# A chunk's sum folded from four lanes to two on GpSimd before VectorE adds to it

**Trace summary.** The page is one execution under the profiler, slowest core; times in us unless marked ns, Lnnn a source line. Parts: engine busy times, 40 slices in busy tenths (PEclk is TensorE's granted clock), DMA queues, the critical chain, the costliest instruction groups (busy, mean ns, idle before and its releaser), DMA issues.

```text
span 1392.7 us, 26056 instructions
## 1 busy us (share of the span) xinstructions
PE 1333.9 (96%) x5620; PEld 988.4 (71%) x5620; DVE 1062.2 (76%) x2978; ACT 811.8 (58%) x2805; POOL 1017.8 (73%) x870
## 2 busy tenths in 40 slices
PE   1889999999999999999999999999999999999998
PEld 1566777777677776777677776777777777777677
DVE  2578888888788888888787888887788887666563
ACT  1456666666566666666666666666666665555462
POOL 7788888787788778787787787878778786643341
PEclk9999999999999999999999999999999999999998
DMA  6531222222222222222222222222222222120000
GB/s 168 190 98 46 64 65 68 69 51 63 61 47 56 65 67 59 55 65 58 45 61 67 67 53 59 60 49 54 66 67 60 53 65 49 45 59 8 3 2 1
DMA packets 132158, 83.72 MB, mean 60 GB/s; under 512 B 93871, under 2 KB 99247, under 8 KB 131776
## 3 DMA queue, kind: packets, MB, share of 16 engines
q1 hardware_dynamic: 121792, 79.89, 21.2%
q0 software_dynamic: 10240, 2.64, 2.4%
HBM read 75.91 MB, written 3.94 MB: 57 GB/s over the span
## 4 chain that ended last, share of the span: by engine, by line
PE 87%; POOL 4%; DVE 3%; issue 3%; DMA 1%; ACT 1%; DVEq 0%; SPq 0%; POOLq 0%; ACTq 0%
PE Y L696 20%; PE Y L697 19%; PE Y L698 19%; PE pX L604 13%; PE pG L616 5%; PE pP L628 4%; POOL rows L311 3%; DVE acc L426 2%; DVE prod L390 1%; PE pP L674 1%; PE pG L628 1%; PE pG L592 1%; POOL acc L344 1%; PE pP L669 1%; PE pP L668 1%
## 5 line engine op out<-in xcount | busy, mean ns | idle before, releaser
L538 ACT ACTIVATE scaled<-Y,eT 128x128 f32<-128x128 f32 x2560 | 728.8, 370 | 522.1 <-PE Y L698 494.2
L426 DVE SCALAR_TENSOR_TENSOR acc<-Y,eT,acc 128x128 f32<-128x128 f32 x2560 | 715.2, 342 | 258.0 <-PE Y L698 238.2
L696 PE MATMUL Y<-k1H,xH 128*128 128x512 f32 x1280 | 637.5, 498 | 21.3 <-DVE acc L426 14.5
L344 POOL TENSOR_TENSOR acc<-acc,scaled 128x512 f32<-128x512 f32 x384 | 502.5, 1308 | 96.4 <-ACT scaled L538 81.0
L697 PE MATMUL Y<-k1L,xH 128*128 128x512 f32 x1280 | 507.3, 396 | 0.0
L698 PE MATMUL Y<-k1H,xL 128*128 128x512 f32 x1280 | 507.0, 396 | 0.0
L311 POOL DMA_INDIRECT rows<-in_table,idx x300 | 314.6, 1049 | 48.6 <-issue 18.9
L696 PEld LDWEIGHTS Y<-k1H,xH 128*128 128x128 f32 x1280 | 242.2, 189 | 127.0 <-issue 54.0
L340 POOL TENSOR_TENSOR acc<-scaled 128x512 f32<-128x512 f32 x128 | 166.7, 1302 | 192.4 <-ACT scaled L538 191.9
L697 PEld LDWEIGHTS Y<-k1L,xH 128*128 128x128 f32 x1280 | 243.4, 190 | 90.0 <-issue 52.8
L698 PEld LDWEIGHTS Y<-k1H,xL 128*128 128x128 f32 x1280 | 241.1, 188 | 57.3
(11 more groups left out here) (69 smaller groups left out, 294.7 us busy)
## 6 DMA issues: line engine op xcount, KB each, us to landing
prod<-e SPq DMA_DIRECT2D x224, 240.0 KB
eRep<-e SPq DMA_DIRECT2D x32, 240.0 KB
rows<-in_table,idx POOLq DMA_INDIRECT x300
eBlk<-eT SPq DMA_DIRECT2D x256, 10.0 KB
e<-rows SPq DMA_DIRECT2D x192, 20.0 KB
G<-in_k SPq DMA_DIRECT2D x1, 2560.0 KB, 11.2
mixed<-e SPq DMA_DIRECT2D x32, 80.0 KB
k<-in_k SPq DMA_DIRECT2D x1, 2560.0 KB
```

Of the source, the lines that this page charges most:

```text
L344: pool.tensor_tensor(total, total, scaled[:, i, :], ALU.add).then_inc(add_done, 1)
L426: dve.scalar_tensor_tensor(total, Y[s % RING][:, q * H:(q + 1) * H], eT[:, g % 2, c, m:m + 1], total, ALU.mult, ALU.add).then_inc(stt_done, 1)
L538: o = act.activation(scaled[:, a, q * H:(q + 1) * H], Y[s % RING][:, q * H:(q + 1) * H], ACT.Copy, scale=eT[:, g % 2, c, m:m + 1])
L696: pe.matmul(y_, xH[:, half, x], k1H[:, w], start=True, stop=False)
```

**Timings so far.**

- median of 3 runs: 1392.04 us (1391.23 to 1396.07)
- profiled execution: 1394.51 us, its span 1392.7 us
- TensorE matmul busy: 1333.9 us (96%)
- VectorE busy: 1062.2 us (76%)
- GpSimd busy: 1017.8 us (73%)
- ScalarE busy: 811.8 us (58%)
- chain that ended last, by engine: PE 87%, POOL 4%, DVE 3%, issue 3%
- costliest work of VectorE: scale-and-add L426, 2560 times, 715.2 us; products L390, 201.6 us; lane sum L410, 128 times, 137.6 us
- costliest work of GpSimd: adds L344 and L340, 512 times, 669.2 us; gathers L311, 314.6 us

**Reference program.**

```python
e = stack([tbl_0[ids[:, 0]], ..., tbl_39[ids[:, 39]]], axis=1)    # 1024 x 40 x 16
x = e
for k in (k0, k1, k2):                                            # k0: 128 x 40 x 40, k1, k2: 128 x 128 x 40
    x = einsum('bhd,bmd,ohm->bod', x, e, k)
    outputs.append(sum(x, axis=-1))
h = concatenate([concatenate(outputs, axis=1), dense_ctx], axis=1)
h = maximum(h @ W_top1 + b_top1, 0)
h = maximum(h @ W_top2 + b_top2, 0)
y = h @ W_top3                                                     # 1024 x 1
```

**Modification.** After its four adds of 512 columns GpSimd does a fifth one of 256 columns per chunk, adding lanes 2 and 3 of `acc` to lanes 0 and 1. VectorE puts its 20 parts of a chunk on those two lanes in turn, so that a part waits for the one two before it instead of four before it, and its lane sum reads 256 elements per partition instead of 512. The count that VectorE's first fold waits for includes the fifth add. The gathers are spread over five adds per chunk instead of four.

```diff
--- before.py
+++ after.py
@@ -29,7 +29,9 @@
 
 
 ABANKS = DBANKS = STEPS // 2
-ADDS = ABANKS - 1
+
+ADDS = ABANKS
+LANES = BANK_M // 2
 STTS = DBANKS * BANK_M
 ACCS = 4
 
@@ -332,9 +334,15 @@
                 for c in range(CHUNKS):
                     K = T * TILE_CHUNKS + g * CHUNKS + c
                     total = acc[:, c % ACCS, :, :].rearrange("p a h -> p (a h)")
-                    for i in range(1, ABANKS):
-                        pool.wait_ge(act_done, ABANKS * K + i + 1)
-                        if i == 1:
+                    for i in range(1, ADDS + 1):
+                        if i < ABANKS:
+                            pool.wait_ge(act_done, ABANKS * K + i + 1)
+                        if i == ABANKS:
+                            pool.wait_ge(add_done, ADDS * K + i - 1)
+                            pool.tensor_tensor(total[:, 0:LANES * H], total[:, 0:LANES * H],
+                                               total[:, LANES * H:], ALU.add
+                                               ).then_inc(add_done, 1)
+                        elif i == 1:
                             if due(K - ACCS + 1):
                                 pool.wait_ge(x2_ready, K - ACCS + 1)
                             pool.tensor_tensor(total, scaled[:, 0, :], scaled[:, 1, :],
@@ -408,7 +416,7 @@
                 if due(K - 1):
                     dve.wait_ge(g_ps, K - 1)
                 dve.tensor_reduce(x2[:, t % 2, :],
-                                  acc[:, t % ACCS, :, :].rearrange("p a h -> p h a"),
+                                  acc[:, t % ACCS, 0:LANES, :].rearrange("p a h -> p h a"),
                                   AX.X, ALU.add).then_inc(x2_ready, 1)
 
             def fold(K, t, d, s):
@@ -420,9 +428,9 @@
                 for q in range(BANK_M):
                     u = d * BANK_M + q
                     m = (ABANKS + d) * BANK_M + q
-                    total = acc[:, t % ACCS, q, :]
-                    if d:
-                        dve.wait_ge(stt_done, STTS * K + u - BANK_M + 1)
+                    total = acc[:, t % ACCS, q % LANES, :]
+                    if u >= LANES:
+                        dve.wait_ge(stt_done, STTS * K + u - LANES + 1)
                     dve.scalar_tensor_tensor(total, Y[s % RING][:, q * H:(q + 1) * H],
                                              eT[:, g % 2, c, m:m + 1], total, ALU.mult,
                                              ALU.add).then_inc(stt_done, 1)
```

**Outcome.** Run time went up by 1.8%.

The changed kernel takes 1417.26 us (median of 4 runs, 1414.56 to 1418.05) against 1393.64 us for the kernel before, a ratio of 1.0178 (95% interval 1.016 to 1.0197): slower by 24 us. The profiled execution has a span of 1416.2 us, 23.5 us more than before.

What follows compares the result with a forecast made beforehand. The prediction took TensorE, busy 96% of the span, to bound the kernel. It summed 1392.0 + 7 (later folds at group borders) - 3.5 (shorter reduce at tile borders and the end) to about 1395 us, range 1387 to 1405.

Steps and rivals of the forecast that it cites:

- TensorE bounds, so the lighter lane sum mostly becomes idle time: Whole kernel: TensorE is busy 96% of the span, so roughly 64 us of VectorE's work saved mostly becomes idle time.
- At a group's border the fold is released by GpSimd: Border between two groups: the first fold also waits for GpSimd's last add, which ended only 0.48 us before the fold.
- The fold starts about 0.3 us later: Border between two groups: new release at about 727.8, so the fold starts 0.3 us later instead of 0.5 us earlier.
- The cost is 0.3 us at some 25 borders, 7 us: Borders between groups: the later fold start, at some 25 such borders, costs about 7 us in all.
- Where VectorE comes late for its own reasons: Some six tile borders: the shorter reduce gives back about 0.5 us a time, 3 us in all.
- The forecast's example, TensorE's longest wait of 3.4 us: Example of VectorE coming late for its own reasons, where the shorter reduce would give back about 0.5 us.
- The last lane sum, on the way to the end, gives 0.5 us: End of the kernel: the last reduce lies on the end's path, and its shortening gives 0.5 us.
- Borders inside a group have room: Borders inside a group: TensorE returns to a bank five steps later, so there is room; no cost counted.
- The rival that ends clearly slower: Folds on two lanes lose their 0.26 us pitch; with lateness, 0.5 us at 32 borders, 1408 us; slower by over 0.5%: 0.30.

**Why the prediction was wrong.**

The main cause of the 24 us: VectorE's first fold of a chunk waits for GpSimd, and the change put one more add into the queue ahead of that release. At the border between two groups, where VectorE has eight folds to do at once and TensorE is waiting for the first bank, the release had 0.48 us to spare before the change. Measured from the start of the lane sum it came 1.14 us later after it (3.07 against 1.93 us), and TensorE, which is busy 95% of the time, lost the delay of the fold in full: 0.8 us at each of 20 borders, 16 us. The rest of the 24 us is in small parts: some 4.6 us more busy time of the matmuls and 2 us of other idle time, whose causes no run isolated, and about 1 us of waits in the first 100 us. The same extra add that nobody waited for left the time at 1392.42 us beside 1392.56 us; awaited, with VectorE's work unchanged, it made 1417.50 us, the time of the change; and the change with its gathers moved away from the two tight releases took 1396.57 us.

What was predicted: 1395 us, with 1387 to 1405 as the range and 0.30 for a kernel slower by over 0.5%. Point by point:

- TensorE bounds, so the lighter lane sum mostly becomes idle time. Right, though the lane sum lost 82.6 us and not 64. VectorE lost 80.8 us of busy time and waits 159.7 us for GpSimd. With the long lane sum left in place the time was the same.
- At a group's border the fold is released by GpSimd, and a gather stands between the last add and the new one. Right in kind: VectorE's wait there (1.74 us) ends with the fifth add, and the gather runs from 742.28 to 743.52 us.
- The fold starts about 0.3 us later. This is the term that failed. Measured from the start of the lane sum, the fold starts 3.19 us later where it started 2.41 us later before: 0.78 us of delay, over twice the forecast. The forecast took 1.05 us for the gather and 0.65 us for the add, 1.70 us. From the end of the fourth add to the fold it took 2.28 us: 0.15 us of gap, a gather of 1.24 us, an add of 0.76 us, and 0.12 us until VectorE started. The gather that went from ahead of the fourth add gave back 1.02 us (that add ended 0.91 us after the start of the lane sum, before the change 1.93 us), where the forecast had allowed about 0.9 us. In a queue that sets a release the gaps and the long instances count, not the mean of one instruction alone.
- The cost is 0.3 us at some 25 borders, 7 us. The count was near, with a wait at all 26 borders from 134 to 1155 us, 20 of them within tiles, and right was that TensorE pays one for one: 0.78 us more delay of the fold, 0.80 us more wait (1.01 against 0.21 us). Over the 20 borders 0.8 us each makes 16 us in place of the 7 us.
- Where VectorE comes late for its own reasons, the shorter lane sum gives back 0.5 us, 3 us at some six tile borders. It hardly did. Over the five tile borders from 366 us on TensorE waited 9.3 us for its banks before and 8.6 us after; at the one ahead of these, near 210 us, 0.95 us before and 1.77 us after. At one of the five it waited 1.29 us for ScalarE and 0.53 us for VectorE, 1.82 us, before, and 1.79 us for VectorE after. At this border VectorE sat idle for 2.63 us on its own account ahead of the lane sum, against 2.32 us before, which ate half of the 0.65 us saved. Why that gap grew stays open. The forecast's example, TensorE's longest wait of 3.4 us, was misread. It lies in the first tile, and there too the fold waited for GpSimd, as the trace of the kernel before shows:

```profile
88.46 2.16 DVE L426 SCALAR_TENSOR_TENSOR acc<-Y,eT,acc 128x128 f32<-128x128 f32 x8 [2.15 <-POOL acc L344]
...
89.64 0.79 PE L696 MATMUL Y<-k1H,xH 128*128 128x512 f32 x1 [3.39 <-DVE acc L426]
```

- The last lane sum, on the way to the end, gives 0.5 us. It took 0.42 us in place of 1.02 us, but TensorE waited 1.46 us for it in place of 0.87 us, so no gain shows.
- Borders inside a group have room. True for the change as it was made: no wait of TensorE lies there. But the room is small. With three gathers put behind the border's release, VectorE waited 3.51 us for the next chunk's release and TensorE 0.71 us for the bank; this version took 1408.81 us.
- The rival that ends clearly slower: each fold waits for the second one before it, which breaks their pitch of 0.26 us, and together with the lateness of the release this gives 1408 us. The pitch held: four folds take about 1.12 us and eight about 2.15 us, before and after. The slower end came by the other half, the lateness of the release alone. It was priced only together with the pitch.

The gather between the two adds was not the culprit by itself. With the gathers spread as before, one stands ahead of the fourth add, the release comes as late, and the kernel took 1412.92 us, which its interval does not tell from the change's time. What counts is all the work in GpSimd's queue ahead of the release. With that spread, VectorE's old work and a small awaited add on a spare tile, of 32 columns, the kernel took 1400.42 us. That add took 238 ns in the median, which the 0.48 us would have covered, but 0.58 us at the borders, where it ran beside VectorE's product; the fold came 0.27 us later than before the change, and TensorE waited 0.27 us more.

In the changed kernel its adds took 745 and 1,292 ns for 256 and 512 columns (medians), which is about 2.1 ns a column and leaves some 0.2 us for the instruction itself, so that half of the columns costs 58% of the time. The Trainium skill, "GPSIMD Engine Reference", section "3.1 Elementwise — side-by-side cycle accounting", gives about 2.6 cycles per element for a two-input operation and a dispatch cost for each instruction; at the 1.2 GHz that it uses, an estimate from it is 2.2 ns a column, and the trace agrees for these adds. An add of a spare tile to itself was quicker: 618 ns for 256 columns and 238 ns for 32, 1.7 ns a column.

**What to carry to other kernels.**

Before work is moved from a busy engine to a freer one, look at which of the two releases the other: here VectorE (76% busy) waited for GpSimd (73% busy), so every piece put ahead of the release lengthened the chain that feeds TensorE, and what VectorE saved was spent in waiting. Measure the slack at the tightest border, not on average, and sum the whole queue ahead of the release with its gaps, each piece at what it takes at that place and not at its median; with 0.48 us to spare, an added 0.75 us is a loss at each border, and so was an add with a median of 0.24 us that took 0.58 us there. Filler work, such as gathers, belongs behind a release that has no room, but only as far as the next release can bear it: the same instructions in another order gave 1396.57 in place of 1417.26 us.

**What the runs showed of the hardware.**

VectorE's lane sum did not scale with its elements: 1,075 ns for four lanes of 128 (512 elements), 429 ns for two (256), a factor of 2.5. The two forms differ in the length of the innermost run too, four strided elements or two; which of it counts was not tried.

A two-input product of VectorE takes 688 ns in the median, but 1.49 us where it meets an add on GpSimd, and the fifth add, 745 ns in the median, took up to 1,295 ns. In the run with the unawaited add VectorE's busy time rose by 33 us though its instructions were those of before. The Trainium skill, "SBUF — State Buffer", section "Who interferes with whom", says that VectorE and GpSimd share a pair of ports, and that a VectorE operation with both inputs in SBUF contends with GpSimd's reads; these longer instances agree with it, though no run here separated them. Longer operations of VectorE by themselves did not set the time: with 33 us more of its busy time the kernel ran in 1392.42 us. Where the stretched operation is one that a tight release waits for, it counts: the awaited add of 32 columns took 0.58 us at the borders, against 238 ns in the median, and that kernel took 1400.42 us.
